# A decoder kernel whose first loads and half of whose last loads are issued by a second engine

## The diff under test

At the start the three constants, `Wqk` and `Wov` are issued by ScalarE and no longer by SyncE. At the end the second load of each pair (`b = 2p + 1`) is issued by ScalarE, the first (`b = 2p`) by SyncE, in the same order of pairs. ScalarE's eight loads stand in its list behind `shared_silu` of pairs 5 and 6 and ahead of that of pair 7. Sizes, targets and the semaphores that the users wait for are the same.

```diff
--- before.py
+++ after.py
@@ -283,6 +283,7 @@
         DVE_MAXED = {4: (3, 7), 5: (3, 7), 6: ()}
         DVE_MASKED = {1: (2, 3, 6, 7), 3: (), 4: (2, 3, 6, 7), 5: (3, 7), 6: ()}
         FOLD = 2 * PAIRS + 2
+        ARRIVING = (5, 0, 1, 6, 2, 7, 3, 4)
 
         block = stack.enter_context(nc.Block())
 
@@ -1824,6 +1825,10 @@
                 if late(U, 34) is not None:
                     turned5(late(U, 34))
 
+            for dst, src in ((idn, ident), (caus, causal), (vecs, vec)):
+                act.dma_start(dst[:], src).then_inc(s_const, 16)
+            act.dma_start(Wqk[:], w_qk).then_inc(s_w[0], 16)
+            act.dma_start(Wov[:], w_ov).then_inc(s_ov, 16)
             for U in range(-3, UNITS - 1):
                 if U == PAIRS - 1:
                     act.wait_ge(s_bf, 1)
@@ -1852,9 +1857,17 @@
                 if t + 2 < TILES:
                     copy_out(xtT[(t + 2) % 3], "xt", t + 2)
                     pick_weights(t + 2)
-            for p in range(AHEAD, PAIRS):
+            for p in range(AHEAD, PAIRS - 1):
                 for e in range(SH):
                     shared_silu(p, e)
+            for r in range(4):
+                act.wait_ge(s_yt[r], 16 * ((TILES - r + 3) // 4))
+            for p in ARRIVING:
+                b = 2 * p + 1
+                rows_of = routed_y[b * P * TOPE:(b + 1) * P * TOPE, :].rearrange("(p k) d -> p (k d)", k=TOPE)
+                act.dma_start(routed[b].rearrange("p k d -> p (k d)"), rows_of).then_inc(s_routed[p], 16)
+            for e in range(SH):
+                shared_silu(PAIRS - 1, e)
 
 
         @block.gpsimd
@@ -2054,12 +2067,8 @@
                 sp.dma_start(dst[:, :, D:WIDE], blanks[:, i * n:(i + 1) * n, :]).then_inc(s_init, 16)
 
             sp.dma_start(X[:, 0:2, :], x[:, 0:2, :]).then_inc(s_x0, 16)
-            for dst, src in ((idn, ident), (caus, causal), (vecs, vec)):
-                sp.dma_start(dst[:], src).then_inc(s_const, 16)
-            sp.dma_start(Wqk[:], w_qk).then_inc(s_w[0], 16)
             sp.dma_start(X[:, 2:4, :], x[:, 2:4, :]).then_inc(s_x1, 16)
             sp.dma_start(X[:, 4:6, :], x[:, 4:6, :]).then_inc(s_x2, 16)
-            sp.dma_start(Wov[:], w_ov).then_inc(s_ov, 16)
             sp.dma_start(X[:, 6:B, :], x[:, 6:B, :]).then_inc(s_x3, 16)
             for dst, src in ((mask4[:], mask), (tq[:], tokq), (tk, tokk)):
                 sp.dma_start(dst, src).then_inc(s_mask, 16)
@@ -2151,9 +2160,10 @@
                 sp.dma_start(xt[t % 6], sorted_x[bass.ds(at, P), :]).then_inc(s_xt[t % 6], 16)
             for r in range(4):
                 sp.wait_ge(s_yt[r], 16 * ((TILES - r + 3) // 4))
-            for b in (2 * p + j for p in (5, 0, 1, 6, 2, 7, 3, 4) for j in two):
+            for p in ARRIVING:
+                b = 2 * p
                 rows_of = routed_y[b * P * TOPE:(b + 1) * P * TOPE, :].rearrange("(p k) d -> p (k d)", k=TOPE)
-                sp.dma_start(routed[b].rearrange("p k d -> p (k d)"), rows_of).then_inc(s_routed[b // 2], 16)
+                sp.dma_start(routed[b].rearrange("p k d -> p (k d)"), rows_of).then_inc(s_routed[p], 16)
             for p in (0, 1, 2, 3, 4, 5, 6, 7):
                 if p < AHEAD:
                     sp.wait_ge(added[p], 2)
```

## The program it belongs to

```python
x = x + _L0_attn_ref(_layernorm(x), qk, ov)      # first: scores = einsum('bsd,de,bte->bst', x, qk, x) / 16, causal softmax
...
# the last block, on h = _layernorm(x)
shared_out = (silu(h @ ws_gate.T) * (h @ ws_up.T)) @ ws_down.T
topk_w, topk_idx = top_k(sigmoid(h @ gate_weight.T), 2)
topk_w = topk_w / topk_w.sum(-1, keepdims=True) * 2.5
y = einsum('tei,ehi->teh', silu(g) * u, w_down)          # every expert
routed_out = einsum('te,teh->th', combine, y)             # two of them for each token
x = x + routed_out + shared_out
```

## Where the time went without the edit

| what | before |
|---|---|
| median of 3 runs | 757.47 us (756.66 to 757.78) |
| the profiled execution, own time | 755.98 us |
| its span in the profile | 754.2 us |
| TensorE busy | 727.0 us (96%) |
| VectorE, ScalarE, GpSimd busy | 64%, 52%, 40% |
| DMA packets | 67961, 69.92 MB, 93 GB/s over the span |
| last fortieth of the span | PE 7, DVE 5, ACT 0, DMA 8 tenths busy, 324 GB/s |

### Profiler output for the unedited kernel

One profiled execution on the slowest core, in us unless ns is written; L12 is line 12 of the kernel. 1 busy time (PEld: TensorE's weight loads), 2 busy tenths in 40 slices (PEclk: granted clock), 3 DMA queues, 4 the chain that ended last, 5 costly groups with the idle time before them and its releaser, 6 DMA issues.

```text
span 754.2 us, 19008 instructions
## 1 busy us (share of the span) xinstructions
PE 727.0 (96%) x7189; PEld 602.1 (80%) x7189; DVE 481.7 (64%) x1384; ACT 390.9 (52%) x951; POOL 301.5 (40%) x397
## 2 busy tenths in 40 slices
PE   8999999999899999989999999999999999899997
PEld 7887777777688888878888887777877777789996
DVE  5685788878754544354555655678777767756545
ACT  3445677767633323324676554454544446457750
POOL 2444333345232421221112125566666735726650
PEclk9999999999999999999999999999999999999999
DMA  8997223310055553200100003000001001235538
GB/s 300 402 248 159 78 79 103 113 34 2 25 174 143 141 152 109 58 8 3 31 3 4 3 3 117 29 17 17 17 7 40 31 31 44 86 112 173 174 117 324
DMA packets 67961, 69.92 MB, mean 93 GB/s; under 512 B 22720, under 2 KB 58560, under 8 KB 66848
## 3 DMA queue, kind: packets, MB, share of 16 engines
q1 hardware_dynamic: 64464, 59.37, 26.1%
q0 software_dynamic: 3408, 9.34, 3.7%
HBM read 39.03 MB, written 29.40 MB: 91 GB/s over the span
## 4 chain that ended last, share of the span: by engine, by line
PE 78%; DVE 11%; ACT 3%; issue 2%; POOL 2%; DMA 2%; SPq 1%; ACTq 0%; POOLq 0%; DVEq 0%
PE pj L403 12%; PE pj L396 8%; PE sc L609 7%; PE ov L622 7%; PE ov L558 5%; PE sc L804 5%; PE sc L514 5%; PE sc L485 4%; PE pj L390 4%; PE sc L462 3%; DVE mx L1101 3%; PE pj L546 2%; PE sc L535 2%; PE ov L812 2%; PE pj L567 2%
## 5 line engine op out<-in xcount | busy, mean ns | idle before, releaser
L1638 ACT ACTIVATE pr<-sc 128x512 f32<-128x512 f32 x128 | 66.1, 606 | 66.4 <-PE sc L514 66.4
L1647 ACT ACTIVATE pr<-sc,mx 128x128 f32<-128x128 f32 x256 | 72.9, 379 | 31.4 <-DVE mx L1101 30.3
L1123 DVE TENSOR_REDUCE mx<-sc 128x4 f32<-128x512 f32 x120 | 74.5, 683 | 22.5 <-PE sc L485 22.5
L1876 POOL TENSOR_SCALAR ve<-mv 128x2 f32<-128x2 f32 x40 | 17.6, 440 | 173.5 <-DVE mv L1036 173.1
L609 PE MATMUL sc<-xnT,W 128*128 128x256 f32 x256 | 62.4, 388 | 2.6 <-DVE mx L1123 2.6
L1696 ACT ACTIVATE hT<-sc,vecs 128x256 f32<-128x256 f32 x64 | 30.1, 475 | 65.8 <-PE sc L609 65.8
L622 PE MATMUL ov<-W,hT 128*128 128x256 f32 x256 | 60.5, 381 | 0.0
L609 PEld LDWEIGHTS sc<-xnT,W 128*128 128x128 f32 x256 | 48.1, 193 | 9.1 <-DVE mx L1123 2.8
L622 PEld LDWEIGHTS ov<-W,hT 128*128 128x128 f32 x256 | 49.0, 192 | 6.9
L1623 ACT ACTIVATE oT<-ov 128x512 f32<-128x512 f32 x48 | 28.9, 603 | 46.6 <-PE ov L558 46.6
L1101 DVE TENSOR_REDUCE mx<-sc 128x4 f32<-128x512 f32 x64 | 42.8, 684 | 13.4 <-PE sc L535 13.4
(11 more groups left out here) (259 smaller groups left out, 1753.5 us busy)
## 6 DMA issues: line engine op xcount, KB each, us to landing
sorted_x<-more_xT SPq DMA_DIRECT2D x15, 1152.0 KB, 7.3
kM<-sorted_x SPq DMA_DIRECT2D x39, 129.0 KB, 2.1
cT<-in_ctxT SPq DMA_DIRECT2D x16, 256.0 KB, 3.6
pr<-kept_at SPq DMA_DIRECT2D x32, 128.0 KB, 3.1
W<-in_w SPq DMA_DIRECT2D x2, 1024.0 KB, 15.2
cT<-in_ctx SPq DMA_DIRECT2D x8, 256.0 KB, 3.5
oT<-kept_at SPq DMA_DIRECT2D x16, 128.0 KB, 3.2
hd<-kept_at SPq DMA_DIRECT2D x16, 128.0 KB, 3.3
```

The costliest lines, as they stand in the source:

```text
L1123: last = v.tensor_reduce(dst, bank[b][:, :].rearrange("p (c i s) -> p c i s", c=C, i=2), AX.X, ALU.max, negate=True)
L1638: a(pr[n % 4][:], four(b), ACT.Exp).then_inc(drained[b], 1)
L1647: last = a(pr[n % 4][:, i, :], bank[b][:, i * S:(i + 1) * S], ACT.Exp, bias=mxg[n % 4][:, i:i + 1])
```

## Expected

TensorE was taken to bound the kernel almost throughout, but pair 0's rows to set the pace in the last 20 us. 757.47 + 2.4 = 759.9 us, the start's 0.1 us left to the range of 758.4 to 761.4 us.

## Measured

Change in run time: +1.2%.

The changed kernel took 767.5 us (median of 8 runs, 764.16 to 770.29), the kernel before, run beside it, 757.74 us (10 runs, 756.08 to 759.83). The ratio is 1.0122 (95% interval 1.0099 to 1.0146): slower by about 9 us.

What follows compares the result with a forecast made beforehand.

Steps and rivals of the forecast that it cites:

- term of the start: At the start: nothing gained; constants issued beside x may hold it up by some 0.1 us, left to the range.
- term of the end: Row loads at the end: pair 0's second load comes 1.5 to 2.7 us later, taken as 2.4 us.
- a later arrival moves the end by as much: Last 20 us: TensorE works without a gap from pair 7's product, so pair 0's delay moves the end equally.
- A second issuer brought no bandwidth: Row loads at the end: issuing four takes 1.86 us, a load 0.68 us; a second issuer adds no bandwidth.
- the forecast 740 us: End, ScalarE: silu of pair 7 slips to about 740 us behind eight issues, still ahead of VectorE.
- The rival of the prediction: End: second queue served at once, loads overlap better, pair 0 by 737 us, 756.0 us; faster by over 0.2%: 0.07.

## Review

### Why the prediction was wrong

The direction was right and the size was not: 759.9 us (758.4 to 761.4) was forecast, 767.5 us measured. The prediction's term for the start and its term for the end were both too small, and its step from a late arrival to a late end left out the clock.

**The main cause.** Loads that TensorE and VectorE need first were moved to a second queue, where they share the sixteen DMA engines with loads of SyncE that are needed only later, instead of standing ahead of them. At the start that costs 3.9 us: with the start of the change alone the kernel took 761.4 us (ratio 1.0052), and the product with `Wqk` began at 11.69 instead of 8.24 us. At the end it costs 5.9 us: with the end alone it took 763.47 us (ratio 1.0078), and the rows of pair 0 came 9.54 instead of 4.94 us after the first issue.

**The term of the start, 0.1 us and left out of the sum, was mis-sized; it measures 3.9 us.** No row of the kernel before stood behind the 0.1 us. The prediction said that VectorE waits only for the first part of `x` and that `Wqk` was there before TensorE wanted it, so that moving these loads changes nothing. What the rows of before showed was that the wait did not bind, not that it had room. Before, the constants and `Wqk` stood in one line ahead of the rest of `x`; after, they took turns with it. The size of the packets was not reckoned with. In the whole change SyncE's queue sent 77 packets from 6 to 8 us and ScalarE's 66, but SyncE's were of 8.8 KB and ScalarE's of 1.7 KB. The constants had been issued 0.5 us earlier than before (`vecs` at 1.65, not 2.12 us) and arrived at about 9.0 us. With the start of the change alone and the large part of `x` cut into 2 KB lines, for which SyncE makes four more issues, TensorE's wait for these loads vanished and the kernel took 758.61 us (ratio 1.0013, 0.9995 to 1.0031).

**The term of the end, 2.4 us, had the mechanism right and the size wrong; it measures 5.9 us.** It said that issuing was not the limit, that ScalarE would start 2 us late behind its silu, and that some seven loads instead of three would stand ahead of pair 0's second. All of this is in the trace: by 747.32 us SyncE's queue had moved 1.62 MB, some six loads, and ScalarE's 0.48 MB, not quite its second load. With one queue and only the order changed, so that this load is the eighth, the rows came 9.21 us after the first issue and the kernel took 762.43 us (ratio 1.0065). Two sizes failed. A load was put at 0.68 us from a stretch of 386 GB/s, 738.50 to 741.20 us, which begins when pair 0 has just landed; the stretch in which pair 0's loads travel had 309 GB/s in the changed kernel, 0.85 us a load, and four places then cost 3.4 us, not 2.7. The profiles have a delay of 4.5 us, and 4.3 with the one-queue order alone, against the 4.94 us of the kernel before. Two other profiles with the end untouched have 5.43 and 5.90 us, against which the delay is 3.5 to 4.0 us; 2.4 us is too small by any of them. The second size is the tail, which the next step takes up. The rate grows as the loads go on, in the kernel before too (347 GB/s from 736 to 739 us, 388 from 739 to 742); why was not isolated.

**The step "a later arrival moves the end by as much" failed.** In the profiles it moves it by more. TensorE stood idle for 4.47 us and then worked at a granted clock of 0.50 (1.2 GHz) until about 756.4 us, so that the stretch from its resumption to the last sum took 10.32 instead of 8.51 us: 1.8 us on top. It took 10.23 us with the end alone and 10.57 us with the one-queue order. The change is not the only way to such a tail, though: with the end untouched it took 8.51 us in two profiles and 10.19 us, at a clock of 0.50, in a third. How often it is long in the kernel before is not on record, so how much of the 5.9 us in the medians it makes stays open.

**What held.** A second issuer brought no bandwidth: an issue of a row load took SyncE some 0.45 us, its transfer 0.68 us or more, and with two queues the engines moved 309 and 310 GB/s from 741.00 to 746.40 us, 1.7 to 7.1 us after the first issue, where the kernel before had 347 GB/s 2.4 to 5.4 us after it. The Trainium skill, "DMA: Bandwidth & Descriptors", section "Issuing engines are not separate DMA queues", says that starting loads from several engines saves only the time to issue them, since all run on the same DMA engines; here that was all there was to save, and it was not on the path. The silu of pair 7 did slip, further than the forecast 740 us: with the end alone it began at 741.31 us, since ScalarE's eight issues took 5.3 us and not 3.8. It cost nothing: in the whole change it was ready by 747.65 us, before VectorE's product at 750.31 us. The rival of the prediction, in which the loads of both queues overlap better and the kernel takes 756.0 us, did not occur in any run.

With the end alone but the loads of pairs 5, 0 and 1 kept whole and first on SyncE, the kernel took 759.6 us (ratio 1.0022): the place of pair 0's load is most of the end's cost. In its profile the rows of pair 0 came 6.61 instead of 4.94 us after the first issue and the tail took 9.99 instead of 8.51 us; how the 1.7 us in the medians divide stays open.

### What to carry to other kernels

In these runs the order of one queue worked as a priority: what stood first arrived first. A load that is wanted first can lose that when it goes to a second queue beside loads that are wanted later, and more so, as at the start here, when the lines of its neighbours are long. Before moving a load, ask what will share the engines with it, not only whether it was waited for; and where the load gates TensorE, price the slower clock that may follow the wait as well.

### What the runs showed of the hardware

- At the start two filled queues sent nearly equal numbers of packets: 161 and 163 from 6 to 8 us with 2 KB lines, 77 and 66 with 8.8 KB beside 1.7 KB. At the end the second queue was slow to get its share: 120 and 37 packets in the microsecond from 743.32 us, 104 and 104 in that from 747.32.
- TensorE's clock can fall at the end without any edit there. With the start of the change alone and the last part of `x` in 2 KB lines, TensorE's gaps ahead of its two products for pair 7 were 0.97 and 1.15 us. They were 0.38 and 1.15 us in the kernel before and 0.49 and 1.19 us with the start of the change alone, both at a clock of 1.00 there. The windows of the first read:

```profile
743.00:745.00 2.00, 0.92 (x3) 0.82 (x4) 1.84 (x6) 0.00 (x0) 0.00 (x0) 0.89 1.06 403
745.00:747.00 2.00, 2.00 (x6) 1.57 (x5) 0.96 (x4) 0.00 (x0) 0.00 (x0) 0.50 1.05 384
747.00:749.00 2.00, 2.00 (x8) 1.65 (x8) 2.00 (x6) 0.00 (x0) 0.00 (x0) 0.75 1.04 396
```

  and the tail took 10.19 instead of 8.51 us (744.08 to 754.27). Whether the longer first gap decided it was not tested. The runs of one kernel spread with their mean clock: those of the whole change go from 764.16 us at a mean clock of 0.996 to 770.29 us at 0.989. Part of such a spread does not come from the edits: between 320 and 360 us the clock was 0.96 in five of the seven profiles, that of the kernel before among them, and 1.00 in the other two, whose edits are all at the end of the kernel.
- An issue can get long: one of ScalarE's row loads took 1.68 us to issue at 743.43 us, with the loads of both queues outstanding, where the other seven took 0.34 to 0.69 us.
